# A block of attention and experts: a plan of its own for the first batch, and maxima taken in 64 half units

**Profile.** One profiled execution on the slowest core, in us unless ns is written; L12 is line 12 of the kernel. 1 busy time (PEld: TensorE's weight loads), 2 busy tenths in 40 slices (PEclk: granted clock), 3 DMA queues, 4 the chain that ended last, 5 costly groups with the idle time before them and its releaser, 6 DMA issues.

```text
span 2271.5 us, 26533 instructions
## 1 busy us (share of the span) xinstructions
PE 1945.4 (86%) x10928; PEld 841.2 (37%) x10928; DVE 938.8 (41%) x1286; ACT 705.2 (31%) x861; POOL 492.8 (22%) x577
## 2 busy tenths in 40 slices
PE   4534824798899999998899999998899999999998
PEld 3200103352223445452223445542223445444443
DVE  5364124448711346438611355448511455122122
ACT  1002814121165244222164243221264243220211
POOL 2335854343000134100000234100000243000013
PEclk9655955899999999999999999999999999999999
DMA  3524733654211234530211245431112244311233
GB/s 108 171 78 160 247 119 111 241 152 183 74 57 56 112 121 166 196 112 38 75 56 56 112 139 192 151 112 57 66 48 94 83 158 158 121 74 71 96 112 130
DMA packets 93136, 264.81 MB, mean 117 GB/s; under 512 B 11088, under 2 KB 47184, under 8 KB 84304
## 3 DMA queue, kind: packets, MB, share of 16 engines
q1 hardware_dynamic: 93008, 263.06, 33.0%
HBM read 181.10 MB, written 81.92 MB: 116 GB/s over the span
## 4 chain that ended last, share of the span: by engine, by line
PE 62%; DVE 20%; POOL 7%; DMA 4%; issue 4%; ACT 2%; SPq 1%; POOLq 0%; DVEq 0%; ACTq 0%
PE ps L794 21%; PE ps L783 21%; DVE mrow L1050 11%; PE ps L694 4%; PE ps L632 4%; PE ps L658 4%; DMA wst<-in_w 2%; PE ps L680 2%; POOL xres L542 2%; PE ps L643 2%; PE ps L723 2%; PE ps L617 1%; DVE y L1079 1%; POOL wso L559 1%; DMA x1b<-scr_x 1%
## 5 line engine op out<-in xcount | busy, mean ns | idle before, releaser
L783 PE MATMUL ps<-ht,wring 128*128 128x512 f16 x3072 | 690.2, 381 | 11.2 <-DMA wring<-scr_w 11.2
L794 PE MATMUL ps<-wring,hid 128*128 128x512 f16 x3072 | 698.6, 380 | 0.0
L783 PEld LDWEIGHTS ps<-ht,wring 128*128 128x128 f16 x3072 | 296.6, 98 | 384.7 <-issue 46.4
L794 PEld LDWEIGHTS ps<-wring,hid 128*128 128x128 f16 x3072 | 289.3, 98 | 401.0 <-issue 64.8
L1050 DVE TENSOR_REDUCE mrow<-ps 128x2 f32<-128x2048 f32 x128 | 293.5, 2293 | 90.4 <-PE ps L658 87.7
L873 ACT ACTIVATE p<-ps 128x1024 f32<-128x1024 f32 x256 | 246.4, 1023 | 125.7 <-PE ps L680 125.6
L1171 DVE TENSOR_TENSOR hid<-act,hid 128x512 f16<-128x512 f32 x128 | 98.3, 768 | 365.5 <-ACT hid L915 365.2
L1190 DVE SCALAR_TENSOR_TENSOR zt<-ps,tvs,zt 128x512 f32<-128x512 f32 x128 | 95.4, 745 | 351.1 <-PE ps L794 351.1
L914 ACT ACTIVATE act<-ps,b 128x512 f32<-128x512 f32 x128 | 87.7, 686 | 459.5 <-PE ps L783 459.5
L658 PE MATMUL ps<-kz,qa 48*128 48x512 f16 x512 | 91.3, 440 | 140.9 <-DVE mrow L1050 131.3
L529 POOL TENSOR_TENSOR vare_y<-mv_y,eps 128x1 f32<-128x1 f32 x32 | 6.1, 189 | 897.6 <-DVE mv_y L1006 897.6
(11 more groups left out here) (122 smaller groups left out, 1477.2 us busy)
## 6 DMA issues: line engine op xcount, KB each, us to landing
wring<-scr_w SPq DMA_DIRECT2D x64, 1024.0 KB, 4.9
wst<-in_w SPq DMA_DIRECT2D x48, 512.0 KB, 4.9
scr_w<-wso SPq DMA_DIRECT2D x48, 512.0 KB, 3.6
xa<-in_x SPq DMA_DIRECT2D x32, 512.0 KB, 4.5
xres<-in_x SPq DMA_DIRECT2D x32, 512.0 KB, 4.5
scr_x<-xres SPq DMA_DIRECT2D x32, 512.0 KB, 2.6
scr_z<-zt SPq DMA_DIRECT2D x32, 512.0 KB, 2.9
zt<-scr_z SPq DMA_DIRECT2D x32, 512.0 KB, 4.1
```

The source lines that it names most:

```text
L783: last = pe.matmul(dst, wring[:, slot, c, w, f % 2 * P:(f % 2 + 1) * P], ht[a][:, c, half * BANK:(half + 1) * BANK], start=third == 0 and ...
L794: last = pe.matmul(dst, hid[a][:, c, t * P:(t + 1) * P], wring[:, 2 * dh:2 * dh + 2, c, w, :], start=c == 0 and i == 0, stop=c == DC - 1 a ...
```

**Starting point.**

| what | us |
|---|---|
| time, median of 3 runs (2271.09 to 2273.87) | 2272.96 |
| the profiled execution: its own time | 2273.26 |
| the profiled execution: span in the profile | 2271.5 |
| PE busy | 1945.4 (86%) |
| DVE busy | 938.8 (41%) |
| ACT busy | 705.2 (31%) |
| POOL busy | 492.8 (22%) |
| PE busy in 0 to 400 (eight windows of 50 us, summed) | 188.8 |
| PE busy in 1000 to 1100, in 1500 to 1600 | 85.3, 86.8 |

**Task.**

```python
# x: (4, 1024, 1024); 8 heads of 16; 3 experts of 1024 x 1024 x 1024
a = layernorm(x)
q, k, v = a @ Wqk.T + Wqk_b, a @ Wv.T + Wv_b      # split into heads
attn = softmax(q @ k.T) / sqrt(128)               # per head, 1024 x 1024
x = x + layernorm((attn @ v) @ Wo.T + Wo_b)
h = layernorm(x)
ratio = mean(|h[307:]|) / (mean(|h[:307]|) + 1e-8)        # per batch
gate = softmax(concat(h, ratio) @ gate_w + gate_b)        # per token
val, idx = top_k(gate, 2); val = val / (sum(val) + 1e-8)
# the two experts of a batch are those that its first token chose
y = sum(val[..., i:i+1] * expert[idx[0, i]](h) for i in (0, 1))
x = x + layernorm(y)                              # expert: w2 . f(w1 . h), f = tanh, gelu or silu
```

**Patch.** Batch 0 gets a list of its own (BARE, 142 slots in place of 192), the later batches another (BESIDE, 192 slots). In BARE all eight tiles of x are loaded at once into the place of later tiles, ScalarE normalises them, and the second half of the front has buffers of its own. Maxima are taken in 64 units of half the keys, into two banks; batch 0 alternates between two pairs of banks, later batches use one pair. A join of the two halves makes the maxima of a query half; the scores of query half 0 are then put beside the maxima of half 1, and the output projection of half 0 beside the scores of half 1. Scores use one pair of banks (batch 0 alternates in its second half). Tiles 0 to 3 of y have one buffer, tiles 4 to 7 two. Some memsets move from GpSimd to VectorE, v32 is packed more closely, q/k placements are waited for by half, and of the 48 weight pieces 28 instead of 34 lie in the first batch's slots, 20 instead of 14 in those of the first expert stage.

```diff
+FIRST = 142
 SLOTS = 192
+MAXIMA = 64
+PAIRS = 64
+STEPS = 32
...
+def plan(front, lags, qk, v, maxima, join, scores, heads, hlags, hidden, glags, sums, onward):
+    ...
+    values = {scores + 2 * i + 2: i for i in range(STEPS)}
+    copy = {scores + 16 * u + 16: u for u in range(4)}
...
+BARE = plan(front=range(8), lags=(0, 0, 1, 2), qk={6: 0, 7: 1, 10: 2, 11: 3},
+            v={8: (0, 1), 9: (2, 3), 14: (4, 5), 16: (6, 7)}, maxima=12, join=(44, 76), scores=51,
+            heads=(87, 93, 99, 105, 118, 120, 122, 124), hlags=(1, 3, 5, 7),
+            hidden=(116, 117, 119, 121, 127, 129, 131, 133), glags=(1, 2, 3), sums=136, onward=141)
+BESIDE = plan(front=(0, 3, 6, 9, 16, 19, 22, 25), lags=(1, 2, 2, 3), qk={13: 0, 14: 1, 29: 2, 30: 3},
+              v={15: (0, 1), 16: (2, 3), 31: (4, 5), 32: (6, 7)}, maxima=36, join=(68, 100), scores=76,
+              heads=(112, 119, 126, 133, 150, 154, 158, 162), hlags=(1, 2, 3, 4),
+              hidden=(146, 150, 154, 158, 162, 166, 170, 174), glags=(1, 2, 3), sums=178, onward=183)
...
-    SPLIT_SLOT[30 + (_n * 26) // 10 if _n < 26 else 100 + 9 * (_n - 26) if _n < 34 else 194 + 3 * (_n - 34)] = _n
+SPLIT_SLOT = {(9 + 16 * n // 5 if n < 24 else 86 + 7 * (n - 24) if n < 28 else FIRST + 2 + 2 * (n - 28)): n
+              for n in range(NSPLIT)}
...
+    def max_bank(b, i):
+        return PAIR[0] if b or i % 2 else EXPERT[0]
+    def score_bank(b, i):
+        return EXPERT[0] if b == 0 and i >= PAIRS // 2 and i % 2 else S_BANK
+    def y_buf(t):
+        return y_a if t < 4 or t % 2 == 0 else y_b
...
         def maxima(b, i):                                    # TensorE
-            qh, ql, hp = i // 16, i // 4 % 4, i % 4
+            qh, kh, ql, hp = i // 32, i // 16 % 2, i // 4 % 4, i % 4
...
-                pe.wait_ge(max_free, b * 32 + i)
-            for k in range(2):
-                for j in range(2):
+            if b and i:
+                pe.wait_ge(max_free, b * MAXIMA + i)
+            elif i >= 2:
+                pe.wait_ge(max_free, i - 1)
+            for j in range(2):
...
         def scores(b, i):
-            if i == 0:
-                pe.wait_ge(max_free, (b + 1) * 32)
-            if i % 16 == 0:
+            if i % 32 == 0:
                 pe.wait_ge(m_placed[qh], (b + 1) * 64)
-            for pair in range(2):
+            if b or i <= PAIRS // 2:
                 if i:
-                    pe.wait_ge(exp_done, b * 64 + 2 * i + pair - 1)
+                    pe.wait_ge(exp_done, b * PAIRS + i)
+            else:
+                pe.wait_ge(exp_done, i - 1)
...
         def maxima(b, i):                                    # VectorE
-            nc.vector.reduce_max(mrow[:, qh, col:col + 5:4],
-                                 ps[:, PAIR[0]:PAIR[0] + 4, :].rearrange("p (j a) n -> p j (a n)", j=2),
-                                 AX.X).then_inc(max_free, 1)
+            nc.vector.reduce_max(mpart[:, kh, col:col + 5:4], ps[:, bank:bank + 2, :], AX.X).then_inc(max_free, 1)
+        def join_maxima(b, qh):
+            nc.vector.tensor_tensor(mrow[:, 0:32], mpart[:, 0, :], mpart[:, 1, :], ALU.max
+                                    ).then_inc(max_joined, 1)
```

More of the change, by code:

```diff
@@ L37 @@
 QKROWS = 3 * E
+VW = E + 1
 SROWS = 3 * E + 2
[L41 to L59, removed]
+MAXIMA = 64
+PAIRS = 64
+STEPS = 32
+@dataclass
+class Plan:
+    stats: dict
+    norm: dict
+    turn: dict
+    high: dict
+    low: dict
+    qk: dict
+    qk_evac: dict
+    qk_out: dict
+    v: dict
+    maxima: dict
+    join: dict
+    scores: dict
+    values: dict
+    copy: dict
+    heads: dict
+    project: dict
+    y_evac: dict
+    y_norm: dict
+    x1: dict
+    hnorm: dict
+    hturn: dict
+    hsplit: dict
+    gate: dict
+    sums: int
+    onward: int
@@ new lines, in moved @@
+def moved(table, by):
+    return {k + by: n for k, n in table.items()}
+def plan(front, lags, qk, v, maxima, join, scores, heads, hlags, hidden, glags, sums, onward):
+    stats = {k: t for t, k in enumerate(front)}
+    evac = moved(qk, 1)
+    values = {scores + 2 * i + 2: i for i in range(STEPS)}
+    copy = {scores + 16 * u + 16: u for u in range(4)}
+    tail = {k: t for t, k in enumerate(heads)}
+    hid = {k: t for t, k in enumerate(hidden)}
+    return Plan(
+        stats=stats, norm=moved(stats, lags[0]), turn=moved(stats, lags[1]), high=moved(stats, lags[2]),
+        low=moved(stats, lags[3]), qk=qk, qk_evac=evac, qk_out={k + 1: n // 2 for k, n in evac.items() if n % 2},
+        v=v, maxima={maxima + i: i for i in range(MAXIMA)}, join={k: n for n, k in enumerate(join)},
+        scores={scores + i: i for i in range(PAIRS)}, values=values, copy=copy, heads=tail,
+        project=moved(tail, hlags[0]), y_evac=moved(tail, hlags[1]), y_norm=moved(tail, hlags[2]),
+        x1=moved(tail, hlags[3]), hnorm=hid, hturn=moved(hid, glags[0]), hsplit=moved(hid, glags[1]),
+        gate=moved(hid, glags[2]), sums=sums, onward=onward)
@@ L104, in program @@
     kz = at("kz", [P, HP, NT], F16, 136 * kb)
-    v32 = at("v32", [P, TT, H, 32], F32, 144 * kb)
-    r1 = 152 * kb
+    v32 = at("v32", [P, TT * H * VW + 32 - VW + 1], F32, 144 * kb)
+    y_a = at("y_a", [P, D], F32, 149 * kb - 512)
+    r1 = 153 * kb - 512
     xa = at("xa", [P, 3, D], F32, r1)
     xt = [at(f"xt{i}", [P, DC, BANK], F16, r1 + 12 * kb + 8 * kb * i) for i in range(2)]
+    xa0 = at("xa0", [P, TT, D], F32, 0)
+    xt0 = [at(f"xt0_{i}", [P, DC, BANK], F16, 64 * kb + 8 * kb * i) for i in range(2)]
     wqkv = at("wqkv", [P, 2, DC, 3 * HD], F16, r1 + 28 * kb)
@@ L119, in program @@
     bo = at("bo", [P, D], F32, r1 + 36 * kb)
-    ot = [at(f"ot{i}", [P, 2, P], F16, r1 + 40 * kb + 512 * i) for i in range(2)]
-    place = [200 * kb]
+    place = [201 * kb - 512]
     def small(name, shape, dt=F32):
@@ L145, in program @@
     jobs = small("jobs", [1, NB * 2], I32)
-    mrow = small("mrow", [P, 2, P])
+    mpart = small("mpart", [P, 2, 32])
+    mrow = small("mrow", [P, P])
+    ot = [small(f"ot{i}", [P, 2, P], F16) for i in range(2)]
     ms = [small(f"ms{i}", [P, 2, P], F16) for i in range(2)]
     KINDS = ("x", "y", "x1", "o")
-    stats = {kind: small(f"stats_{kind}", [P, TT, 2, 6]) for kind in KINDS}
+    stats = {kind: small(f"stats_{kind}", [P, 2, 2, 6]) for kind in KINDS}
     mv = {kind: small(f"mv_{kind}", [P, TT, 2]) for kind in KINDS}
@@ L184, in program @@
     split_saved = [sem(f"split_saved{i}") for i in range(3)]
+    x0_landed = [sem(f"x0_landed{i}") for i in range(TT)]
     xa_landed = [sem(f"xa_landed{i}") for i in range(3)]
@@ L199, in program @@
     qk_stored = [sem(f"qk_stored{i}") for i in range(2)]
-    qk_placed = sem("qk_placed")
+    qk_placed = [sem(f"qk_placed{i}") for i in range(2)]
     v_mm = sem("v_mm")
@@ L282, in evacuated, with oo_bank, turn_bank, x_tile @@
             eng.wait_ge(evac_done, job * HALF_JOB + n + 1)
+    def oo_bank(t):
+        return PAIR[0] if t < 4 else O_BANK
+    def y_buf(t):
[4 more added lines that the diff above has]
+        return EXPERT[0] if b == 0 and i >= PAIRS // 2 and i % 2 else S_BANK
+    def turn_bank(b, t):
+        return EXPERT[0] if b == 0 and t % 2 else TAIL_TP
+    def x_tile(b, t):
+        return xa[:, t % 3, :] if b else xa0[:, t, :]
+    def x_half(b, half):
+        return xt0 if b == 0 and half else xt
     block = ctx.enter_context(nc.Block())
@@ L303, in store_qk @@
             if b:
-                sp.wait_ge(qk_placed, (b - 1) * PLACES * 16 + PLACES * 16)
+                sp.wait_ge(qk_placed[half], b * PLACES * 16)
             for m in range(2):
@@ L320, in place_qk @@
                     r = j * HR + slot * E
-                    sp.dma_start(qa[r:r + E, :, cols], src[0, slot % 2, j][:, :, cols]).then_inc(qk_placed, 16)
-                    sp.dma_start(kz[r:r + E, :, cols], src[1, slot // 2, j][:, :, cols]).then_inc(qk_placed, 16)
+                    sp.dma_start(qa[r:r + E, :, cols], src[0, slot % 2, j][:, :, cols]).then_inc(qk_placed[half], 16)
+                    sp.dma_start(kz[r:r + E, :, cols], src[1, slot // 2, j][:, :, cols]).then_inc(qk_placed[half], 16)
         def store_maxima(b, qh):
@@ L425, in store_out @@
             sp.dma_start(out_v[b, t], zt[:, t % 3, :]).then_inc(out_stored[t % 3], 16)
-        for t in range(3):
-            load_x(0, t)
+        load_x0(0)
+        load_x0(1)
         sp.dma_start(wqkv_raw[:], io["wqkv_t"].rearrange("(c p) n -> p c n", p=P)).then_inc(raw_in, 16)
+        for t in range(2, TT):
+            load_x0(t)
         sp.dma_start(bqk[:], io["bqk"]).then_inc(const_in, 16)
@@ L446, in _ @@
                     sp.dma_start(scr["wo"], wo16[:].rearrange("p a n -> p (a n)")).then_inc(w_saved, 16)
[L447 to L455, removed]
-                    load_wo(b)
[L457 to L462, removed]
+                if k in s.qk_out:
+                    store_qk(b, s.qk_out[k])
+                    place_qk(b, s.qk_out[k])
+                if k - 2 in s.join:
```

(155 more changed lines are left out.)

306 lines of the change are left out of this document (149 added, 157 removed).

**Forecast.** Bounds: the first batch's attention phases waiting for each other until 410 us, then TensorE in three mixed stages, waiting 18.6 us each for reductions. Sum: 2273 - 140 (first batch) - 46 (mixed stages) + 10 (weight pieces) = 2097; predicted 2098 us, range 2062 to 2148.

**Outcome.** Faster: a run takes 3.0% less time than it did.

The kernel takes 2204.32 us after the change (median of 4 runs, 2202.44 to 2205.76) against 2272.03 before, a ratio of 0.9701 with a 95% interval of 0.9684 to 0.9718: faster by about 68 us. The forecast was 2098 us, 175 us faster.

The account below looks back on a forecast made before the run.

Parts of the forecast that it names:

- the preparation of the expert weights: First expert stage: 20 weight pieces instead of 14, each about 4.2 us of GpSimd plus its load; charged 10 us.
- First batch: Before the first expert matmul: all phases overlap more, so the experts start near 270 us instead of 410, 140 us earlier.
- The tail: End of the first batch: four of eight tail tiles lie beside scores, leaving 65 us where 125 stood.
- The front: Start of the first batch: x comes at once, so the maxima start at 70 us, 30 earlier.
- the middle: First batch: reductions end near 155 us, half the exponentials lie beside them, scores end near 205 instead of 285.
- First expert stage: First of three mixed stages: 5 us shorter, with the reduction wait mostly gone and 10 us charged for weight pieces.
- Later stages: Second and third mixed stages: half-size reductions fit under expert matmuls, most of the 18.6 us wait goes, 15 us each.
- The other side: Three mixed stages: single bank pair stalls each of 128 slots 0.5 us, costing 192 us, ending near 2290; slower: 0.03.

**Why the prediction was wrong.**

The direction was right and the gain was less than half of what was forecast: 68 us instead of 175. Of the missing 107 us, 53 are missing in the first batch, 43 in the first expert stage and 10 in the two stages behind it. The main cause is in the first batch: from the first reduction of maxima to the last exponential it took 179.3 us, where the forecast had 135 and the kernel before 174.3, so the overlap of scores with reductions did not make this stretch shorter at all. What the first batch won came from the front (19.5 us) and the tail (72.6). The second cause is the first expert stage, where weight pieces and table loads cost 32.4 and 15.5 us.

The forecast charged 10 us for the preparation of the expert weights. With each weight piece cut to a quarter of its load and its GpSimd work, the changed kernel takes 2150.7 us, 54 less, and the old kernel with the same cut gains 21, so the pieces cost the change 33 us. Most of that is in the first expert stage (32.4 us against 7.4). In the first batch both orders pay about the same for them, and with lighter pieces the changed kernel's experts still start at 305.3 us, 35 after the forecast's 270.

*First batch, forecast 140 us shorter, measured 87.* The forecast put the maxima's start at 70 us, the last exponential at 205 and the experts at 270; measured are 82.1, 261.4 and 322.9. The tail was sized well (65 forecast, 61.5 measured from the last exponential to the experts). The front was 12 us too optimistic. (For the kernel before, the forecast let the scores end at about 285 us; the last exponential ended at 275.9, and what its chain shows from there to 290 is weight pieces.) The step that failed is the middle: the forecast let the reductions run back to back to 155 us, as if nothing shared their slots, with half of the exponentials hidden beside them and no time for placing the maxima. Alone the reductions do keep that pace (with the scores moved behind the maxima they end at 156.6 us, and the experts start 25.3 us later), but beside the scores they ended at 192.1, and the second half of the exponentials began at 207.0. Two things held them.

The first is a wait of 20.3 us. The low part of the first maxima was ready in VectorE at 125.1 us, and SyncE, which works in slot order, stored it only at 141.0, behind stores and loads of weight pieces. The timeline of the changed kernel shows it:

```profile
124.85 0.28 DVE L1167 TENSOR_TENSOR ms<-ps,ms 128x128 f16<-128x128 f32 x1
...
139.83 0.34 SPq L447 DMA_DIRECT2D scr_w<-wso  x1
...
141.03 1.03 SPq L405 DMA_DIRECT2D scr_m<-ms  x2
...
149.54 0.61 PE L756 MATMUL ps<-qa,kz 50*128 50x512 f16 x2 [20.34 <-DMA qa<-scr_m]
```

The reductions of the second half stood still with it, because their matmuls come behind the waiting scores in TensorE's order. For the second placing TensorE waited only 2.6 us.

The second is the pace of the scores. In the first half of the first batch they have one pair of banks, where the kernel before used two in turn. So each score unit waits for the exponential of the one before it, and that exponential for its scores. Timeline of the changed kernel at a granted clock of 1.00, then one line of the kernel before at 1.00, in which four exponentials follow each other without a wait:

```profile
170.17 1.02 ACT L966 ACTIVATE p<-ps 128x1024 f32<-128x1024 f32 x1 [0.51 <-PE ps L756]
...
171.25 0.39 PE L756 MATMUL ps<-qa,kz 50*128 50x512 f16 x2 [0.90 <-ACT p L966]
...
171.68 1.02 ACT L966 ACTIVATE p<-ps 128x1024 f32<-128x1024 f32 x1 [0.49 <-PE ps L756]
```

```profile
246.17 3.80 ACT L873 ACTIVATE p<-ps 128x1024 f32<-128x1024 f32 x4
```

An exponential starts about every 1.51 us here, and also after 192 us, when no maxima are left between the scores; before, it was about 1.0 us. The first 32 took 52.8 us instead of 32.8, at the same granted clock (window of the kernel before, then of the changed one; the fourth busy time is ScalarE's, the clock stands behind the fifth):

```profile
211.00:244.00 33.00, 29.04 (x190) 5.71 (x186) 1.16 (x6) 30.58 (x34) 19.90 (x15) 0.90 0.74 245
```

```profile
150.00:203.00 53.00, 36.64 (x237) 7.71 (x233) 29.64 (x31) 33.36 (x34) 40.27 (x30) 0.90 0.75 252
```

The forecast hid these 32 beside 37 us of reductions. The reductions went at the scores' pace instead. The second 32, beside the output projection, took 54.5 us, near the 50 that the forecast left for them. That the single pair sets the pace is read from these traces and the kernel's waits; no run gave the first half a second pair.

With lighter pieces the first exponential comes 19.2 us earlier and the experts only 17.6. What was given back is again the pace: 30 us of the moved work ran at a granted clock of 0.50, and the first 32 exponentials took 58.9 us instead of 52.8. A kernel with the same first batch and 0.81 in that window had them done in 54.1 us and started its experts another 8.2 us earlier. Moving the pieces' transfers from SyncE to GpSimd's own queue did not help either (2201.4 us): the first exponential came 12.2 us earlier, but the last pieces then stood between the tail tiles beside the second half of the scores, whose exponentials took 66.4 us instead of 54.5.

*First expert stage, forecast 5 us shorter, measured 38.3 longer.* Two separate costs; without both the stage takes 502.1 us. 20 pieces instead of 14 stand between the front's statistics on GpSimd and ahead of the second layer's weights: with lighter pieces the stage is 32.4 us shorter, where the same cut saves the old order 7.4. Of the 32.4 us, 6.9 are TensorE's busy time: with whole pieces the stage was granted a clock of 0.95, with lighter ones 0.98. And the scores moved to later slots, where they share ScalarE with the second expert of the batch. By the reference's gate the first batch's second expert is the one with silu, the later batches' the one with tanh. The profile shows 15 table loads (ScalarE fetching the tables of another function) of 1,283 ns for exponentials and 15 for activations in this stage, and one of each or fewer in the later ones; with tanh for all experts the stage is 15.5 us shorter and the kernel 13 us faster (2191.2 us). The forecast had no term for this. The Trainium skill, in "ScalarE: Activation LUTs", section "Table sets: the hidden batching unit", lists exp and tanh in one set and advises to batch activations by set. This trace agrees: in the two later stages, where tanh stands beside the exponentials, ScalarE has four table loads each and none between the two. The same page, under "What ACT_TABLE_LOAD costs", gives about 1283 ns for the load and 1380 ns of draining per switch; the first figure is that of the trace, the drain does not show in it: ScalarE is idle 6.8 us in all before the 30 loads. Timeline of the changed kernel, ScalarE (the exponential ends at 628.61, the load takes until 629.91):

```profile
627.59 1.02 ACT L966 ACTIVATE p<-ps 128x1024 f32<-128x1024 f32 x1 [0.70 <-PE ps L756]
628.63 1.28 ACT L1011 ACT_TABLE_LOAD   x1
...
629.93 0.69 ACT L1011 ACTIVATE act<-ps,b 128x512 f32<-128x512 f32 x1
```

*Later stages, forecast 15 us shorter each, measured 9.2 and 11.1.* The mechanism was right: the half-size reduction, 1.22 us, fits under the expert matmuls, and TensorE's wait of 18.6 us for it is gone. TensorE's idle time fell by 19.5 and 17.1 us. What the forecast left out is the price of the finer grain: TensorE's busy time rose by 10.3 and 6.0 us. Four maxima matmuls in a row kept the expert matmuls behind them back by 0.54 us; two groups of two take 0.33 us each. This is read from the traces and not tried by a run of its own.

*The other side.* The forecast's way to a slower kernel, one pair of banks making each score unit wait about 0.5 us for its exponential, was placed in the three mixed stages. There it did not come about: in the two later ones the scores waited 0.0 us, and in the first expert stage 2.5 or 2.6 once the table loads were gone. In the first half of the first batch, where the forecast did not look for it, it did: 1.51 us from one exponential to the next instead of about 1.0.

With lighter pieces and tanh for all experts together the kernel takes 2129.4 us, inside the forecast range of 2062 to 2148. That does not bear the forecast out, since lighter pieces alone take 21 us from the kernel before too. The rest to 2098 is the first batch (experts at 297 instead of 270) and the finer grain.

**What to carry to other kernels.**

When a stretch is made shorter, list the background work that shares its queues and engines and does not shrink with it; divide its total by the new length before pricing the overlap. When two phases are to share slots, price one round of the new loop (scores, exponential, next scores) with the buffers that are left to it, because both phases then go at that pace. When work moves to other slots, ask which functions it will alternate with on ScalarE, and for which inputs. Halving a unit to hide its consumer has a price on the producer: read it in the producer's busy time over the stage, because the mean of one matmul hardly moved (381 to 387 ns).

**What the runs showed of the hardware.**

The same first batch, in the same order, took 305.3 us in one kernel and 297.1 in another that differ only in a later activation function; the window 131 to 161 us was granted 0.50 in the one and 0.81 in the other. 0.50 is the 1.2 GHz level; the 50 us of scores and values that followed the maxima, where both were kept apart, were granted it throughout. Differences of some 8 us between first batches of these kernels are therefore not read as effects of an edit.
